# Batch 0's context ahead of the cross weights, keys and queries by two transfers, and a new order of the stages

### Which function is being tuned?

```python
x = x + tanh(g_xattn[0]) * cross_attention(layernorm(x), ctx)      # 16 heads, keys and values from ctx
x = x + tanh(g_ffn[0]) * ragged_attention(layernorm(x))            # 8 heads, four slices of the tokens see 256, 128, 64, 32 features
x = x + tanh(g_xattn[1]) * (layernorm(x) * decayed_sum(ctx * ctx)) # r = 0.9 r + ctx_t^2
src = layernorm(x)                                                 # its own norm, then gain and bias
src = src + relative_attention(src) @ wo                           # 16 heads, scores q.k + q.p of the distance
x2 = layernorm(src)
gate = top 4 of 32 of sigmoid(x2 @ sel_w)
moe = sum over e of gate_e * (relu(x2 @ keys_e) @ values_e)        # 32 experts, 128 wide
x = x + tanh(g_ffn[1]) * (src + moe)
```

### What was edited?

The first loads are issued in another order: the context of batch 0 goes ahead of the cross weights, and these come by two transfers with a semaphore each, first the keys' and then the queries'. TensorE waits for the keys' weights before it projects the keys of batch 0, and for the scaled query weights only before it projects the queries. The word lists of all five engines are replaced; the diff shows the start of each. The number of filler matmuls is the same, and so is the work of every stage.

```diff
--- before.py
+++ after.py
@@ -141,85 +141,85 @@
     sp="""
-        place:0.0 fetch:0.0 place:0.1,1.0 stage:0.0 fetch:1.0 place:1.1 fetch:2.0 place:2.0,2.1 fetch:3.0 stage:1.0 place:3.0,3.1 stage:2.0 fetch:4.0
-        place:4.0 stage:3.0 place:5.0 stage:4.0,5.0 fetch:5.0,6.0 place:6.0 stage:6.0 pos_store:0.0 stage:7.0 place:7.0 pos_load:0.0 stage:8.0,9.0
-        rel_store:8.0,8.1 rel_load:8.0,8.1 rel_store:8.2,8.3 rel_load:8.2 rel_store:9.0 rel_load:8.3 rel_store:9.1 rel_load:9.0 rel_store:9.2 rel_load:9.1
...
+        place:0.0 fetch:0.0 place:0.1 fetch:1.0 place:1.0 stage:0.0 place:1.1 stage:1.0 place:2.0 fetch:2.0 place:2.1 fetch:3.0 place:3.0 fetch:4.0 place:3.1
+        stage:2.0 place:4.0 stage:3.0,4.0 place:5.0 fetch:5.0 stage:5.0,6.0,7.0 place:6.0 pos_store:0.0 pos_load:0.0 place:7.0 stage:8.0,9.0 rel_store:8.0,8.1
+        rel_load:8.0 rel_store:8.2 rel_load:8.1 rel_store:8.3 rel_load:8.2 rel_store:9.0 rel_load:8.3 rel_store:9.1 rel_load:9.0 rel_store:9.2 rel_load:9.1
...
     pool="""
-        clear:0.0 rstd:0.0 selectors:0.0 clear:1.0 rstd:1.0,2.0,3.0 scale:0.0 bias:0.0 square:0.0 bias:1.0 clear:2.0 scale:0.1 bias:2.0 split_low:0.0 zero:4.0
-        square:1.0,2.0 rstd:4.0,4.1 bias:3.0,4.0 scale_wq:1.0 scale:1.0 zero:5.0 rstd:5.0 square:3.0 rstd:5.1 scale:1.1,2.0 split_low:0.1 scale:2.1 rstd:6.0
...
+        clear:0.0 rstd:0.0,1.0,2.0 clear:1.0 rstd:3.0 bias:0.0 selectors:0.0 square:0.0 clear:2.0 scale:0.0 split_low:0.0 square:1.0 scale:0.1 split_low:0.1
+        square:2.0 scale:1.0 zero:4.0 scale:1.1 rstd:4.0,4.1 bias:1.0,2.0 scale_wq:1.0 bias:3.0 split_low:1.0 rstd:5.0,5.1 scale:2.0 zero:5.0 square:3.0
...
     pe="""
-        input_T:0.0 qk:0.0 input_T:1.0,2.0 qk:1.0 scores:0.0 input_T:3.0 qk:2.0 scores:0.1 transpose:0.0 scores:0.2 v:0.0 transpose:0.1 scores:0.3 values:0.0
-        transpose:0.2 scores:1.0 qk:3.0 values:0.1 scores:1.1 inverse_T:0.0 transpose:0.3 decayed:0.0 transpose:1.0 scores:1.2 values:0.2,0.3 scores:1.3 v:1.0
-        transpose:1.1 out:0.0 values:1.0 transpose:1.2 scores:2.0,2.1 values:1.1 v:2.0 values:1.2 inverse_T:1.0 transpose:1.3 scores:2.2 decayed:1.0
...
+        input_T:0.0 qk:0.0 input_T:1.0 qk:1.0 input_T:2.0 scores:0.0 qk:2.0 scores:0.1 transpose:0.0 scores:0.2 v:0.0 transpose:0.1 scores:0.3 input_T:3.0
+        decayed:0.0 values:0.0 scores:1.0 transpose:0.2 qk:3.0 scores:1.1 transpose:0.3 values:0.1 scores:1.2 transpose:1.0 values:0.2 inverse_T:0.0
+        values:0.3 v:1.0 scores:1.3 transpose:1.1 out:0.0 scores:2.0 transpose:1.2 values:1.0 scores:2.1 values:1.1 decayed:1.0 transpose:1.3 values:1.2
...
     act="""
-        input_copy:0.0 tanh:0.0 high:0.0 input_copy:1.0,2.0 high:1.0 exp:0.0 high:2.0 exp:0.1,0.2 input_copy:3.0 copy_pT:0.1 exp:0.3,1.0 high:3.0
-        inverse_copy:0.0 exp:1.1 decayed_copy:0.0 split_high:0.0 exp:1.2,1.3 copy_pT:1.1 exp:2.0 split_high:0.1 exp:2.1 inverse_copy:1.0 exp:2.2
...
+        input_copy:0.0 high:0.0 input_copy:1.0 high:1.0 input_copy:2.0 tanh:0.0 exp:0.0 high:2.0 exp:0.1,0.2 input_copy:3.0 exp:0.3 copy_pT:0.1 split_high:0.0
+        exp:1.0 high:3.0 exp:1.1 inverse_copy:0.0 split_high:0.1 exp:1.2 decayed_copy:0.0 exp:1.3 copy_pT:1.1 exp:2.0 split_high:1.0 exp:2.1 decayed_copy:1.0
...
     dve="""
-        norm:0.0,0.1 scale_queries:0.0 norm:1.0,2.0,1.1 low:0.0 norm:2.1,3.0,3.1 low:1.0 max:0.0 constants:0.0 max:0.1 low:2.0 max:0.2 copy_pT:0.0 copy_v:0.0
-        max:0.3,1.0 copy_pT:0.2 inverses:0.0 max:1.1 copy_pT:0.3 low:3.0 copy_pT:1.0 max:1.2 heads:0.0 max:1.3 copy_v:1.0 update:0.0 copy_pT:1.2 max:2.0
-        norm:4.0 max:2.1 inverses:1.0 norm:4.1 max:2.2 norm:4.2 copy_pT:1.3 copy_v:2.0 copy_pT:2.0 heads:1.0 max:2.3 update:1.0 norm:5.0 inverses:2.0 max:3.0
...
+        norm:0.0,0.1 scale_queries:0.0 norm:1.0,1.1 low:0.0 norm:2.0,3.0,2.1 low:1.0 max:0.0 constants:0.0 norm:3.1 max:0.1 low:2.0 copy_pT:0.0 max:0.2
+        copy_v:0.0 max:0.3,1.0 copy_pT:0.2 inverses:0.0 max:1.1 copy_pT:0.3 low:3.0 max:1.2 heads:0.0 copy_pT:1.0 copy_v:1.0 max:1.3 update:0.0 max:2.0
+        norm:4.0 copy_pT:1.2 max:2.1 inverses:1.0 norm:4.1 max:2.2 norm:4.2 copy_pT:1.3 max:2.3 copy_pT:2.0 heads:1.0 copy_v:2.0 max:3.0 update:1.0 norm:5.0
...
@@ -366,7 +366,8 @@
 
 
         x_loaded, ctxT_loaded, ctx_loaded = sems("x_loaded", 2), sems("ctxT_loaded", 2), sem("ctx_loaded")
-        w_loaded, relative_loaded = [sem("cross_qk_loaded"), sem("ragged_loaded")], [sem("relative_qk_loaded"), sem("relative_vo_loaded")]
+        w_loaded, relative_loaded = [sem("cross_q_loaded"), sem("ragged_loaded")], [sem("relative_qk_loaded"), sem("relative_vo_loaded")]
+        cross_k_loaded = sem("cross_k_loaded")
         cross_vo_loaded, ident_loaded, rows_loaded = sem("cross_vo_loaded"), sem("identity_loaded"), sem("rows_loaded")
         small_loaded, fixed_loaded, table_loaded, selw_loaded = sem("small_loaded"), sem("shape_constants_loaded"), sem("table_loaded"), sem("selw_loaded")
         consts_set, tanh_done, scaled, bq_scaled, wq_scaled = sem("consts_set"), sem("tanh_done"), sem("consts_scaled"), sem("bq_scaled"), [sem(f"{layer}_wq_scaled") for layer in LAYERS]
@@ -404,8 +405,9 @@
                 xd, cv = a["x"].rearrange("b s d -> s b d"), a["ctx"].rearrange("b s d -> s b d")
 
                 sp.dma_start(x[:, 0:1], xd[:, 0:1]).then_inc(x_loaded[0], 16)
-                sp.dma_start(weights[CROSS][:, 0:2], a["cross_weights"][:, 0:2]).then_inc(w_loaded[CROSS], 16)
                 sp.dma_start(ctxT[:, 0:1], tv[:, 0:1]).then_inc(ctxT_loaded[0], 16)
+                sp.dma_start(weights[CROSS][:, 1:2], a["cross_weights"][:, 1:2]).then_inc(cross_k_loaded, 16)
+                sp.dma_start(weights[CROSS][:, 0:1], a["cross_weights"][:, 0:1]).then_inc(w_loaded[CROSS], 16)
                 sp.dma_start(x[:, 1:B], xd[:, 1:B]).then_inc(x_loaded[1], 16)
                 sp.dma_start(ctxT[:, 1:B], tv[:, 1:B]).then_inc(ctxT_loaded[1], 16)
                 sp.dma_start(weights[CROSS][:, 2:4], a["cross_weights"][:, 2:4]).then_inc(cross_vo_loaded, 16)
@@ -623,14 +625,16 @@
                     if kind(n) == CROSS and b < 2:
                         pe.wait_ge(ctxT_loaded[b], 16)
                     if n == 0:
-                        pe.wait_ge(w_loaded[CROSS], 16)
-                    if batch(n) == 0:
-                        pe.wait_ge(wq_scaled[kind(n)], 1)
+                        pe.wait_ge(cross_k_loaded, 16)
                     take(3, "qk")
                     if kind(n) != CROSS:
                         pe.wait_ge(xT_copied, n + 1)
+                        if batch(n) == 0:
+                            pe.wait_ge(wq_scaled[kind(n)], 1)
                     proj_T(psK, m[f"{layer}_wk"], ctxT[:, b] if kind(n) == CROSS else xnT[:, b])
                     pe.wait_ge(xT_copied, n + 1)
+                    if batch(n) == 0:
+                        pe.wait_ge(wq_scaled[kind(n)], 1)
                     proj_T(psQ, m[f"{layer}_wq"], xnT[:, b]).then_inc(qk_done, 1)
 
                 def project_values(n):
```

More of the change, by code:

```diff
@@ L158 @@
-    pe="""
-        input_T:0.0 qk:0.0 input_T:1.0,2.0 qk:1.0 scores:0.0 input_T:3.0 qk:2.0 scores:0.1 transpose:0.0 scores:0.2 v:0.0 transpose:0.1 scores:0.3 values:0.0
-        transpose:0.2 scores:1.0 qk:3.0 values:0.1 scores:1.1 inverse_T:0.0 transpose:0.3 decayed:0.0 transpose:1.0 scores:1.2 values:0.2,0.3 scores:1.3 v:1.0
-        transpose:1.1 out:0.0 values:1.0 transpose:1.2 scores:2.0,2.1 values:1.1 v:2.0 values:1.2 inverse_T:1.0 transpose:1.3 scores:2.2 decayed:1.0
[L162 to L183, removed]
@@ new lines @@
+        place:0.0 fetch:0.0 place:0.1 fetch:1.0 place:1.0 stage:0.0 place:1.1 stage:1.0 place:2.0 fetch:2.0 place:2.1 fetch:3.0 place:3.0 fetch:4.0 place:3.1
+        stage:2.0 place:4.0 stage:3.0,4.0 place:5.0 fetch:5.0 stage:5.0,6.0,7.0 place:6.0 pos_store:0.0 pos_load:0.0 place:7.0 stage:8.0,9.0 rel_store:8.0,8.1
+        rel_load:8.0 rel_store:8.2 rel_load:8.1 rel_store:8.3 rel_load:8.2 rel_store:9.0 rel_load:8.3 rel_store:9.1 rel_load:9.0 rel_store:9.2 rel_load:9.1
+        rel_store:9.3 rel_load:9.2,9.3 fetch:6.0 stage:10.0,11.0,12.0,13.0 rel_store:10.0,10.1 rel_load:10.0 rel_store:10.2 rel_load:10.1 stage:14.0
@@ new lines @@
+    pe="""
+        input_T:0.0 qk:0.0 input_T:1.0 qk:1.0 input_T:2.0 scores:0.0 qk:2.0 scores:0.1 transpose:0.0 scores:0.2 v:0.0 transpose:0.1 scores:0.3 input_T:3.0
+        decayed:0.0 values:0.0 scores:1.0 transpose:0.2 qk:3.0 scores:1.1 transpose:0.3 values:0.1 scores:1.2 transpose:1.0 values:0.2 inverse_T:0.0
+        values:0.3 v:1.0 scores:1.3 transpose:1.1 out:0.0 scores:2.0 transpose:1.2 values:1.0 scores:2.1 values:1.1 decayed:1.0 transpose:1.3 values:1.2
+        transpose:2.0 scores:2.2 inverse_T:1.0 scores:2.3 v:2.0 input_T:4.0 values:1.3 transpose:2.1 scores:3.0 transpose:2.2 out:1.0 values:2.0 scores:3.1
+        qk:4.0 values:2.1 decayed:2.0 transpose:2.3 scores:3.2 transpose:3.0 values:2.2 inverse_T:2.0 v:3.0 input_T:5.0 values:2.3 transpose:3.1 scores:3.3
```

(40 more changed lines are left out.)

63 lines of the change are left out of this document (23 added, 40 removed).

### What does the profiler show before the change?

One profiled execution on the slowest core, in us unless ns is written; L12 is line 12 of the kernel. 1 busy time (PEld: TensorE's weight loads), 2 busy tenths in 40 slices (PEclk: granted clock), 3 DMA queues, 4 the chain that ended last, 5 costly groups with the idle time before them and its releaser, 6 DMA issues.

```text
span 268.5 us, 6287 instructions; the slowest of 8 cores (261.8 to 268.5 us)
## 1 busy us (share of the span) xinstructions
PE 233.9 (87%) x1977; PEld 177.7 (66%) x1977; DVE 212.1 (79%) x661; ACT 160.2 (60%) x559; POOL 113.7 (42%) x165
## 2 busy tenths in 40 slices
PE   2966899898897598996986879999999989999994
PEld 1854665576585374763663558877778779888882
DVE  5346678899889758579879797878898998987996
ACT  1026978878776647999995756778747162221210
POOL 6520385775868848318375951581003520000000
PEclk9979999999999779999799889999999999999999
DMA  5712835402553664667762447856440001000001
GB/s 121 260 43 57 226 122 184 130 6 54 150 155 90 182 161 156 187 203 234 205 197 79 124 133 150 214 161 162 115 124 0 2 0 43 0 2 2 1 2 40
DMA packets 37152, 30.08 MB, mean 112 GB/s; under 512 B 2944, under 2 KB 35968, under 8 KB 36992
## 3 DMA queue, kind: packets, MB, share of 16 engines
q1 hardware_dynamic: 36688, 29.60, 38.9%
q10 hardware_dynamic: 432, 0.08, 0.1%
HBM read 19.18 MB, written 9.44 MB: 107 GB/s over the span
## 4 chain that ended last, share of the span: by engine, by line
PE 61%; DVE 17%; ACT 9%; issue 8%; DMA 2%; POOL 1%; SPq 1%; DVEq 0%; ACTq 0%
PE bank L789 15%; PE bank L810 14%; PE bank L618 6%; PE bank L716 5%; PE bank L645 4%; PE bank L727 3%; PE bank L707 3%; PE bank L742 3%; DVE qk_parts L1066 3%; PE bank L690 3%; ACT probs L896 2%; DMA vals_lo<-qk_parts 2%; ACT probs L894 2%; DVE t L1158 2%; PE bank L679 2%
## 5 line engine op out<-in xcount | busy, mean ns | idle before, releaser
L1158 DVE SCALAR_TENSOR_TENSOR t<-bank,gate,t 128x256 f32<-128x256 f32 x124 | 52.1, 477 | 1.4 <-PE bank L810 0.7
L810 PE MATMUL bank<-vals_hi,ctxT 128*128 128x256 f16 x256 | 49.1, 273 | 0.1
L952 ACT ACTIVATE ctxT<-bank 128x512 f16<-128x512 f32 x32 | 19.1, 596 | 45.5 <-PE bank L810 23.2
L896 ACT ACTIVATE probs<-bank,neg_max 128x128 f32<-128x128 f32 x96 | 33.9, 368 | 8.9 <-DVE neg_max L1081 7.4
L810 PE MATMUL bank<-vals_lo,ctxT 128*128 128x256 f16 x128 | 34.9, 273 | 0.0
L507 POOL TENSOR_TENSOR var<-mean_var,eps 128x1 f32<-128x1 f32 x28 | 6.6, 237 | 65.8 <-DVE mean_var L989 65.6
L1145 DVE SCALAR_TENSOR_TENSOR ctxT<-bank,ctxT 128x512 f16<-128x512 f32 x32 | 22.0, 688 | 9.2 <-ACT ctxT L952 9.1
L810 PEld LDWEIGHTS bank<-vals_hi,ctxT 128*128 128x128 f16 x256 | 25.1, 98 | 4.9 <-issue 1.4
L716 PE MATMUL bank<-shape_constants,probs 128*128 128x128 f32 x160 | 25.8, 287 | 2.3 <-ACT probs L894 1.3
L789 PE MATMUL bank<-x2T_hi,keys_hi 128*128 128x256 f16 x128 | 24.9, 277 | 1.8 <-DVE ctxT L1145 1.2
L894 ACT ACTIVATE probs<-rel_shifted,neg_max 128x128 f32<-128x128 f32 x64 | 24.7, 392 | 0.8 <-PE bank L716 0.6
(11 more groups left out here) (152 smaller groups left out, 548.8 us busy)
## 6 DMA issues: line engine op xcount, KB each, us to landing
rel_scratch<-rel_rows SPq DMA_DIRECT2D x8, 512.0 KB, 3.7
rel_shifted<-rel_scratch SPq DMA_DIRECT2D x16, 256.0 KB, 3.8
rel_scratch<-cross_weights SPq DMA_DIRECT2D x8, 512.0 KB, 4.2
keys_staged<-in_keys SPq DMA_DIRECT2D x24, 128.0 KB, 3.3
vals_staged<-in_values SPq DMA_DIRECT2D x12, 256.0 KB, 4.4
cross_weights<-in_cross_weights SPq DMA_DIRECT2D x2, 512.0 KB, 8.6
ragged_weights<-in_ragged_weights SPq DMA_DIRECT2D x1, 1024.0 KB, 6.4
relative_weights<-in_relative_weights SPq DMA_DIRECT2D x2, 512.0 KB, 5.4
```

The source lines that it names most:

```text
L810: ins = nc.tensor.matmul(banks[bank][:, t * D:(t + 1) * D], hT[q % 2][hp][:, j * width + t * P:j * width + (t + 1) * P], vals[vp][:, e, :] ...
L896: ins = nc.scalar.activation(pr[:, k % 2, i, :], banks[score_bank(k)][:, i * S:(i + 1) * S], ACT.Exp, bias=nmax[:, k % 2, i:i + 1], accum_ ...
L952: nc.scalar.activation(hT[q % 2][0], banks[hidden_bank(q)][:], ACT.Relu).then_inc(h_hi, 1)
L1158: nc.vector.scalar_tensor_tensor(acc[:, b], part, own, acc[:, b], ALU.mult, ALU.add).then_inc(y_added, 1)
```

### What were the times without the change?

| | |
|---|---|
| measured times, 3 runs | 275.91, 270.41, 290.48 us (median 275.91) |
| profiled execution, its own time | 270.4 us |
| span of the profiled core (3) | 268.5 us; the cores 261.8 to 268.5 |
| busy: TensorE, VectorE, ScalarE, GpSimd | 87%, 79%, 60%, 42% of the span |
| chain that ended last | TensorE 61%, VectorE 17%, ScalarE 9%, issue 8%, DMA 2% |
| granted TensorE clock, mean | 0.968 on core 3 |

### Did it help?

The edit saved 5.3% of the run time.

The kernel after the change took 257.2 us (median of 4 runs, 255.78 to 258.18), the kernel before 274.27 us (median of 4, one run more than above). All ratios and all means over runs in this document take only executions in the chip's undisturbed state (of the kernel before, 270.41 and 272.64 us here), which is why 0.947 isn't the quotient of the two medians. The profiled execution took 258.18 us, its slowest core a span of 256.4 us.

What follows compares the result with a forecast made beforehand. It took a TensorE busy for 31.65 of 35 us after 25 us and 63.74 of the last 68 as the bound: 270.4 us less 0.5 to 1.0, plus or minus some 2, predicted as 269.8 us (265.8 to 274.5).

Steps and rivals of the forecast that it cites:

- little of it should reach the end: After 25 us, placements and a busy TensorE were to leave only 0.5 to 1.0 us of gain at the end.
- 2 us either way for the reshuffled middle: Swaps after 25 us were to move waits about and take no work away: plus or minus some 2 us.
- the swap at the start: Projection of batch 1 ahead of the transposition of batch 2, around 16 to 17 us: 1.0 us out of the chain.
- a TensorE busy for 31.65 of 35 us: TensorE's busy time after 25 us, cited for why little of the early gain should reach the end.
- sized at up to 0.3 us of gain: First loads: an earlier context and a split weight transfer were to give at most about 0.3 us.
- the fillers are unchanged: Start of the kernel: 18 filler matmuls until 10.96 us, projection right behind; they limit the loads' gain to about 0.3 us.
- Its term for one more issue: First loads on SyncE: one more issue costs about 0.4 us and delays the rest of x, first read at 12.01 us.
- The projection of batch 1 moved ahead of the transposition of batch 2: Around 16 to 17 us: projection then needs only the bank the low parts free, taking 1.0 us out of the chain.
- The 5.10 us placement at 28.69 us: A placement of keys in the chain, its four SyncE issues now behind a context fetch; little gain was to pass it.
- The stated way to a slower end: Middle transfers reordered on SyncE make TensorE wait and its clock fall: 4 us lost, 274 us; slower by over 2%: 0.06.

Runs made afterwards that it cites:

- The new tail behind the old start: Kernel before with old first loads and old order up to about 131 us, new order behind it: 267.73 us, ratio 0.984.
- the start alone: Kernel before with every list in the new order up to about 122 us, old order behind it, old first loads: 263.46 us, ratio 0.968.

### Why was the prediction wrong?

The prediction was 269.8 us (265.8 to 274.5) from 270.4, and the kernel took 257.2 us, a ratio of 0.947.

**The main cause of the gain is the new order of the stages, not the loads.** With the new word lists and the old first loads the kernel took 255.3 us, 0.938 of the kernel before; with the new loads and the old lists it took 271.4 us, 0.994. Between the profiled executions the order alone took 15.4 us off the mean span of the cores: 10.6 us are TensorE's idle time (34.8 to 24.2 us), and 4.9 us its busy time, for the same matmuls (the three are rounded). Over all runs it is 13.9 us, as the profiled execution of the kernel before was a long one. The busy part fits TensorE's time at the lower granted clock of 1.2 GHz, which fell from 13.3 to 4.6 us: 8.7 us at half speed hold about 4.3 us of lost work (an estimate).

**The failed step: "little of it should reach the end", with 2 us either way for the reshuffled middle.** The prediction gave the swap at the start 1.0 us and took away nearly all of it further on. It read a TensorE busy for 31.65 of 35 us as a TensorE that order can't help, and it looked at one wait of the first 25 us. What the kernel could gain stood in the same trace: between 25 and 175 us TensorE's busy time came to 128.8 of 150 us on the profiled core, so 21.2 us were idle. The leads grow from stage to stage and reach the end. With the new order until 60 us and the old behind it, the kernel was 3.6 us ahead at 122 us and 3.5 us at the last hidden stage of the experts (ratio 0.987); with the new order until 122 us, 7.3 us ahead at that stage (0.968); with it all through, 15.4 us (0.938). Each is about 1 us less, or the same, over all runs (2.5, 7.2 and 13.9 us in the mean span). From 175 us on nothing takes a lead back: before, TensorE was busy for 24.99 of the 25 us to 200 and for 63.74 of the last 68.

**The loads: sized at up to 0.3 us of gain, and "the fillers are unchanged" as the bound.** In the old order the loads gave 0.6% (0.1 to 1.2%), and the mean span over the runs didn't fall, so for them alone the size was about right. In the new order they seem to cost 1 to 2 us (255.3 against 257.2 us). The weights of the queries landed as the later of two transfers, and their scaling began at 10.83 instead of 7.05 us on the profiled cores (between 9.6 and 12.5 us on the eight cores, between 6.2 and 8.7 before). The keys were projected at 9.30 us, and the queries had to wait until 11.41; on two other cores even the keys had to wait for their weights, until 11.5 and 12.0 us. Between 11 and 25 us the granted clock was 0.76 on the profiled core, against 0.88 before. On the eight cores TensorE had 4.7 us at 1.2 GHz in the first 25 us on average, 1.3 before, and 0.8 with the new order and the old loads. The prediction looked at what the keys gain, and not at what the queries lose. The filler matmuls that TensorE runs around its first transposition were no fixed bound either: their number stayed, but they ended at 8.7 to 9.5 us on the eight cores instead of 9.9 to 11.0, as the transposition followed 0.2 us or less behind the first seven fillers instead of 0.8. Its term for one more issue was right in kind: the rest of x was first read at 12.65 instead of 12.01 us.

**The projection of batch 1 moved ahead of the transposition of batch 2: right in kind, 1.0 us predicted.** On the profiled cores the projection stood 0.14 us behind the low parts of batch 0 in the chain, instead of 1.06. On the eight cores the pause between the two fell from 0.7 to 0.15 us, so 1.0 us was the size of the slowest core. With the new order and the old loads this projection began 1.05 us earlier on average (14.77 instead of 15.82 us), and with the whole change 0.3 us.

**The 5.10 us placement at 28.69 us was taken as a bound of the early stages.** It was no fixed one. With the whole change the chain has no placement before 88 us; with the new order and the old loads it has one at 28.01 us, of 2.97 us, and the stages behind it still ended 2.0 us earlier. How much hangs on how the lists fit together is shown by the kernel with new lists on the four compute engines and SyncE's old one. It took 262.6 us (0.965). TensorE, now due to take the decayed sums early, stood until 31.55 us for a context whose transfer was issued at 25.04 and took 5.68 us. With that one fetch moved ahead the wait went, and the next transfer that SyncE's list issues late, the second expert chunk (6.32 us from 35.24), took most of the lead back: 260.4 us (0.959). An engine that takes its stages strictly in order turns each transfer issued too late into a wait of everything behind it.

By the PSUM page of the Trainium skill ("PSUM — Partial Sum Buffer", section "Engine vs sequencer instructions"), the queues of ScalarE, VectorE and GpSimd are strict FIFO. The trace agrees for GpSimd, the engine that waited for both transfers: it stood idle for 5.55 and 5.66 us, and nothing behind the waiting stage ran before it.

**A rival that didn't carry the gain: VectorE and GpSimd in each other's way.** A normalization of 128 by 256 on SBUF took VectorE 1.16 us beside a GpSimd instruction and 0.41 us clear of one, and the new order has fewer such meetings: VectorE's excess, its time above such clear durations, is 10.0 instead of 21.5 us per core. With GpSimd's long instructions cut into four, in the old order, it fell to 9.4 us and the kernel took 270.8 us, a ratio of 1.003. So the excess is no measure of the gain. VectorE's waits for GpSimd took part of its place (10.9 instead of 4.0 us per core). GpSimd was busy for 28 us longer in that run, so what the meetings cost on the chain by themselves stays open.

The SBUF page of the Trainium skill ("SBUF — State Buffer", section "SBUF: two separate sides") says that the two engines share a pair of ports by an exclusive lock held for a whole instruction, when VectorE's instruction runs in a two-port mode or reads two inputs from SBUF. The trace agrees: VectorE's low parts, which read one input from PSUM, took 0.34 us with and without a GpSimd instruction beside them.

**The stated way to a slower end, a clock that falls further, did not happen.** TensorE's time at 1.2 GHz went from 13.3 to 9.6 us with the whole change, and between 60 and 100 us the granted clock was 0.96 instead of 0.91. Less idle time doesn't bring this by itself: the kernel with the new order until 122 us and the old behind it was idle for 26.4 us, far less than the 34.8 before, and had 17.1 us at 1.2 GHz. Against the new order all through that is in large part the clock: that kernel's mean span was 8.2 us longer: 2.1 us of idle time and 6.0 us of busy time, rounded, for the same matmuls, and it had 12.5 us more at 1.2 GHz, which hold about 6.2 us of lost work (an estimate, at half speed). Of these 12.5 us 9.8 lie between 122 us and the first hidden stage of the experts. Against the kernel before, the new order is 4.9 us shorter in this stretch, 2.0 us of it idle time and 2.9 us busy time, with 3.0 instead of 6.5 us at 1.2 GHz. Between 122 and 147 us, with nearly the same busy time, TensorE ran 169 matmuls at a granted clock of 0.77 with the old tail and 201 at 0.93 with the new one, on the slowest core of each. Which waits of the old tail bring the clock down wasn't isolated. The new tail behind the old start gave 4.5 us (ratio 0.984, with an interval of 0.968 to 1.000), and the start alone 7.3 us.

### What carries over to other kernels?

A reordering that takes no work away can still win back much of TensorE's idle time outside the stage that is full (here 10.6 us of 34.8) and of its time at the lower clock (8.7 of 13.3 us): add up both before calling a new order noise. A lead carried to the end here, where the last stage keeps one engine busy with hardly a wait. When a transfer is split so that its first part comes earlier, price the second part too, by who waits for it; and when stages of one engine are moved forward, move the transfers that feed them in the issuing queue as well, all of them, or the loss only moves to the next one.

### What did the runs show that had not been expected?

- A wait removed by one word of SyncE's list came back in nearly its full size at the next late transfer: at 36 us the stages were level with those of the new order on all engines, and 5.1 us behind them at 51 us.
- Leads stay nearly constant over long stretches: with the new order until 60 us only, 3.2 to 3.6 us from 122 us to the end, and with the new order until 122 us, 7.6 and 7.3 us at the experts' first and last hidden stage.
- Two parts of an order, each run with the old order for the rest, gave 7.3 and 4.5 us, and the whole 15.4 us. Of the 3.6 us between, 1.5 and 1.6 were lost right behind the places where the two orders meet. The whole order also saved 4.9 us of TensorE's busy time, through the clock, which neither part did.
- The same matmuls kept TensorE busy for 226.9 us with the new order all through and 233.0 us with the old order from 122 us on.
- Cutting GpSimd's instruction of 512 columns (1.17 us) into four of 128 (0.45 us each) more than halved the time that VectorE's instructions took above their durations clear of GpSimd, and the kernel's time stayed (1.003, 0.997 to 1.008).
